# Batch 1's steps at other places among the scores of the second attention

## The diff under test

Four things move: TensorE's steps of batch 1 stand at other score numbers; the projection of row group 2 (`project(1, 0)`) stands among the last scores of the first attention, in bank 3; the banks 0 and 1 hold scores only from pair 32 on (24 before); the scale of the queries enters as a bias of ScalarE's exponential, so batch 0's queries are read by VectorE straight from PSUM, and the first query operand's copy is VectorE's. Cut to its core:

```diff
-            return m % 2 if m < 24 else (m - 24) % 3
+            return m % 2 if m < 32 else (m - 32) % 3
@@ TensorE, last scores of attention 1
-                        if first + 10 <= h < first + 14:
-                            mlp_first(2, 0, h - first - 10)
-                        if h - first in (4, 5, 6, 8, 9):
-                            keep_warm(2 if h - first in (5, 9) else 1, branch_bank(3, 0))
+                        if h - first in (4, 5):
+                            keep_warm(1, branch_bank(3, 0))
+                        if h == first + 6:
+                            project(1, 0)
+                        if h == first + 8:
+                            keep_warm(1, first_bank(2, 0))
+                        if h in (first + 9, first + 11, first + 13):
+                            mlp_first(2, 0, (h - first - 9) // 2)
+                        if h == first + 13:
+                            pe.wait_ge(s["b_exp"], NE)
+                            mlp_first(2, 0, 3)
@@ TensorE, between_attentions
-                        pe.wait_ge(s["b_exp"], NE)
-                        project(1, 0)
-                        keep_warm(4, 3)
@@ TensorE, attention 2
-                            if m == 26:
+                            if m == 34:
-                            if e == 3:
-                                batch1_second(0)
-                                batch1_second(1)
-                            if e == 5:
-                                batch1_second(2)
-                                batch1_second(3)
-                            if e == 9:
+                            if e in (3, 7):
+                                batch1_second((e - 3) // 2)
+                                batch1_second((e - 3) // 2 + 1)
+                            if e == 11:
                                 center(6, 1)
-                            if e == 13:
+                            if e == 17:
                                 variance(6, 1)
-                            if e == 19:
+                            if e == 23:
                                 queries_and_keys(1)
-                            if e in (25, 27):
-                                block_sum(1, (e - 25) // 2)
-                            if e == 31:
+                            if e in (27, 29):
+                                block_sum(1, (e - 27) // 2)
+                            if e == 41:
                                 l3_values(1)
@@ VectorE
+                    if (b, t) == (0, 0):
+                        V.scalar_tensor_tensor(out=xn[:, 0, :], in0=ps[:, 4, :], scalar=v1("l3_bq"), in1=lnv[:, 0, :],
+                                               op0=ALU.add, op1=ALU.mult).then_inc(s["qf"], 1)
+                    elif t == 0:
+                        dv.wait_ge(s["rot"], 1)
+                        V.tensor_tensor(xn[:, 1, :], xn[:, 1, :], lnv[:, 1, :], ALU.mult).then_inc(s["qf"], 1)
-                    V.tensor_scalar(qmul[:, 2:3], qmul[:, 1:2], ROOT_LN_SCALE, None, ALU.mult).then_inc(s["q_scale"], 1)
+                    dv.wait_ge(s["selected"], 1)
+                    V.tensor_scalar(osb[0][:].bitcast(F32R), ps[:, 4, :], 1.0, None, ALU.mult).then_inc(s["q_hi"], 1)
+                            if n == 5:
+                                clamp(1, 0)
                             if n == 6:
-                                for t in range(2):
-                                    clamp(1, t)
-                            if n == 8:
-                                for t in range(2):
-                                    scaled(1, t)
+                                clamp(1, 1)
+                                scaled(1, 0)
                             if n == 9:
+                                scaled(1, 1)
+                            if n == 11:
                                 values(1)
@@ ScalarE
-                    A((lnv, rstd)[t][:, b, :], (xc, sq)[t][:, b, :], ACT.Exp, scale=-0.5).then_inc(s["nrm"], 1)
+                    A((lnv, rstd)[t][:, b, :], (xc, sq)[t][:, b, :], ACT.Exp, scale=-0.5,
+                      bias=qmul[:, 1:2] if t == 0 else 0.0).then_inc(s["nrm"], 1)
-                    A(xn[:, b, :], ps[:, (4, 0)[b], :], ACT.Identity, bias=v1("l3_bq")).then_inc(s["rot"], 1)
+                    if b == 1:
+                        A(xn[:, 1, :], ps[:, 0, :], ACT.Identity, bias=v1("l3_bq")).then_inc(s["rot"], 1)
-                    first_operand(0)
-                            if n == 5:
+                            if n == 6:
                                 square(6, 1)
-                            if n == 7:
+                            if n == 8:
                                 root(6, 1)
-                            if n == 15:
-                                for t in range(2):
-                                    inverse_norm(1, t)
+                            if n == 14:
+                                inverse_norm(1, 0)
+                            if n == 20:
+                                inverse_norm(1, 1)
```

More of the change, by code:

```diff
@@ L165, in build @@
         bk_exp = sb("bias_k_exp", [P, TT, T])
-        qmul = sb("qmul", [P, 3])
+        qmul = sb("qmul", [P, 2])
         warm = sb("warm", [P, T], mybir.dt.bfloat16)
@@ L199, in build @@
         s_warm = sem("warm_zeros")
-        s_ones, s_qmul = sem("ones_rows"), sem("scale_clipped")
+        s_ones, s_qmul = sem("ones_rows"), sem("head_scale")
         att = []
@@ L211, in build @@
                     "qkv", "rot", "hi", "lo", "split_w0", "split_w1", "selected", "selected_hi", "first", "v_mm", "v_ready",
-                    "proj", "qf") + (("b1_out", "b1_rot") if a == 0 else ("qsum", "t1", "t2", "nrm", "q_scale", "ln"))}
+                    "proj", "qf") + (("b1_out", "b1_rot") if a == 0 else ("qsum", "t1", "t2", "nrm", "ln", "q_hi"))}
         BOUNDED = 2
@@ L270, in branch_bank @@
         def branch_bank(k, b):
-            return {(3, 0): 3, (3, 1): 1, (4, 0): 2, (4, 1): 0}.get((k, b), b)
+            return {(3, 0): 3, (3, 1): 3, (4, 0): 2, (4, 1): 0}.get((k, b), b)
         def center_bank(n, b):
@@ L278, in variance_bank @@
         def variance_bank(n, b):
-            return {(5, 0): 5, (6, 0): 3, (5, 1): 0, (6, 1): 0}.get((n, b), 2 + b)
+            return {(5, 0): 5, (6, 0): 4, (5, 1): 0, (6, 1): 0}.get((n, b), 2 + b)
         def first_bank(m, c):
-            return (6, 3, 5, 4, 1, 7, 0, 1)[c] if m == 2 else 4 + c % 4
+            return (6, 4, 5, 0, 1, 7, 0, 1)[c] if m == 2 else 4 + c % 4
         def max_bank(p):
@@ L526, in block_sum @@
                 if b == 1 and t == 0:
-                    pe.wait_ge(att[1]["rot"], 2)
+                    pe.wait_ge(att[1]["rot"], 1)
                 mm(ps[:, ((3, 2), (0, 7))[b][t], :], blocks, (xc, sq)[t][:, b, :],
@@ L962, in scaled @@
                     dv.wait_ge(s["nrm"], n + 1)
[L963 to L968, removed]
+                    if (b, t) == (0, 0):
[4 more added lines that the diff above has]
+                        V.tensor_tensor(xn[:, 1, :], xn[:, 1, :], lnv[:, 1, :], ALU.mult).then_inc(s["qf"], 1)
+                    else:
+                        V.scalar_tensor_tensor(out=qs[:, b, :], in0=ps[:, (5, 1)[b], :], scalar=ROOT_LN_SCALE,
+                                               in1=rstd[:, b, :], op0=ALU.mult, op1=ALU.mult).then_inc(s["qf"], 1)
                 def first_operand(t):
-                    dv.wait_ge(s["selected_hi"], t + 1)
+                    if a == 1 and t == 0:
+                        dv.wait_ge(s["q_hi"], 1)
+                    else:
+                        dv.wait_ge(s["selected_hi"], t + 1 if a == 0 else 1)
                     V.scalar_tensor_tensor(out=(qg[0][:], kfirst[:])[t], in0=osb[t][:], scalar=v1(("q_low", "k_low")[t]),
@@ L1009, in attention @@
                     norm(5, 1)
-                    dv.wait_ge(s["q_scale"], 1)
-                    V.tensor_scalar(qmul[:, 2:3], qmul[:, 1:2], ROOT_LN_SCALE, None, ALU.mult).then_inc(s["q_scale"], 1)
-                    dv.wait_ge(s["q_scale"], 2)
                     for t in range(2):
                         scaled(0, t)
+                    dv.wait_ge(s["selected"], 1)
+                    V.tensor_scalar(osb[0][:].bitcast(F32R), ps[:, 4, :], 1.0, None, ALU.mult).then_inc(s["q_hi"], 1)
                     for t in range(2):
@@ L1341, in inverse_norm @@
                     act.wait_ge(s["ln"], n + 1)
-                    A((lnv, rstd)[t][:, b, :], (xc, sq)[t][:, b, :], ACT.Exp, scale=-0.5).then_inc(s["nrm"], 1)
+                    if t == 0:
+                        act.wait_ge(s_qmul, 2)
+                    A((lnv, rstd)[t][:, b, :], (xc, sq)[t][:, b, :], ACT.Exp, scale=-0.5,
+                      bias=qmul[:, 1:2] if t == 0 else 0.0).then_inc(s["nrm"], 1)
                 def high(t):
@@ L1381, in attention @@
                     values(1)
-                    act.wait_ge(s_qmul, 1)
-                    A(qmul[:, 1:2], qmul[:, 0:1], ACT.Exp).then_inc(att[1]["q_scale"], 1)
                 else:
```

(2 more changed lines are left out.)

## The computation

```python
# block 2 (L2), after its attention
x = x + gate_msa[:, None, :] * out            # out = attention @ Wo
xn = layer_norm(x, norm2_g, norm2_b) * (1 + scale_mlp[:, None, :]) + shift_mlp[:, None, :]
x = x + gate_mlp[:, None, :] * (jax.nn.gelu(xn @ W1, approximate=False) @ W2)
# block 3 (L3), H = 16 heads of 8
h = _ln(x) * (s1 + 1.0) + sh1
q, k, v = split(h @ qkv_w.T + bias)
sm = jnp.exp(jnp.minimum(scale_mul, MAX_SCALE_MUL))
q = q * jax.lax.rsqrt(jnp.sum(q * q, -1, keepdims=True).clip(1e-24)) * sm
k = k * jax.lax.rsqrt(jnp.sum(k * k, -1, keepdims=True).clip(1e-24))
attn = softmax(q @ k.T + attn_bias)
x = x + (attn @ v @ proj_w.T + proj_b) * g1   # then layer norm and MLP
```

## Baseline

| | |
|---|---|
| time, median of 3 | 346.54 us |
| profiled execution: time / span | 344.36 / 342.4 us |
| granted TensorE clock | 0.985 |
| busy TensorE / VectorE / ScalarE / GpSimd | 294.4 / 226.8 / 231.3 / 53.6 us |
| 208 to 216 us: TensorE / VectorE / ScalarE busy, clock | 7.95 / 2.98 / 7.47 us, 1.00 |
| 216 to 225 us | 6.21 / 7.51 / 6.18 us, 0.94 |
| 225 to 235 us | 7.63 / 5.67 / 4.50 us, 0.88 |
| 235 to 245 us | 7.33 / 4.37 / 6.36 us, 1.00 |
| 245 to 255 us | 8.99 / 8.31 / 9.16 us, 1.00 |
| 255 to 265 us | 9.13 / 10.00 / 7.27 us, 1.00 |
| 285 to 295 us | 10.00 / 9.95 / 8.79 us, 1.00 |

### Profiler output for the unedited kernel

One profiled execution on the slowest core, in us unless ns is written; L12 is line 12 of the kernel. 1 busy time (PEld: TensorE's weight loads), 2 busy tenths in 40 slices (PEclk: granted clock), 3 DMA queues, 4 the chain that ended last, 5 costly groups with the idle time before them and its releaser, 6 DMA issues. The chain is left out here.

```text
span 342.4 us, 4085 instructions
## 1 busy us (share of the span) xinstructions
PE 294.4 (86%) x1446; PEld 119.5 (35%) x1452; DVE 226.8 (66%) x251; ACT 231.3 (68%) x354; POOL 53.6 (16%) x43
## 2 busy tenths in 40 slices
PE   8789999899877777777899989776898899997886
PEld 3556533334222212222323434212334344443232
DVE  2873387678988879889340136656689999994201
ACT  5558676525488888888777659765696798982280
POOL 9400330128200000000000104210037000000300
PEclk9999899989999999999999999989999999999999
DMA  7930900051510220120000004410013620000001
GB/s 244 423 153 17 349 3 0 23 173 66 186 52 15 64 63 22 45 64 4 1 2 2 0 0 133 130 61 0 0 60 127 184 63 0 2 0 0 0 3 67
DMA packets 10472, 23.98 MB, mean 70 GB/s; under 512 B 1680, under 2 KB 1808, under 8 KB 9936
## 3 DMA queue, kind: packets, MB, share of 16 engines
q1 hardware_dynamic: 10448, 23.66, 20.4%
HBM read 17.50 MB, written 8.13 MB: 75 GB/s over the span
## 5 line engine op out<-in xcount | busy, mean ns | idle before, releaser
L1484 ACT ACTIVATE prob<-ps 128x512 f32<-128x512 f32 x128 | 70.0, 595 | 23.1 <-PE ps L589 20.6
L1109 DVE TENSOR_TENSOR prob<-prob,bias_k_exp 128x2048 f32<-128x2048 f32 x32 | 73.8, 2342 | 17.2 <-ACT prob L1460 16.7
L1027 DVE TENSOR_REDUCE mx<-ps 128x2 f32<-128x1024 f32 x64 | 76.8, 1222 | 12.3 <-PE ps L574 12.3
L1460 ACT ACTIVATE prob<-ps 128x1024 f32<-128x1024 f32 x64 | 63.1, 1026 | 20.0 <-PE ps L623 11.9
L642 PE MATMUL ps<-prob,vx 128*32 128x512 f32 x512 | 68.9, 611 | 2.0 <-DVE prob L1109 1.9
L589 PE MATMUL ps<-qg,kg 32*128 32x512 f32 x112 | 28.0, 488 | 17.0 <-ACT prob L1484 15.7
L623 PE MATMUL ps<-qg,kg 128*128 128x512 f32 x112 | 37.2, 436 | 2.1 <-DMA kg<-split_k 1.7
L623 PEld LDWEIGHTS ps<-qg,kg 128*128 128x128 f32 x112 | 18.1, 188 | 29.9 <-ACT prob L1460 16.1
L589 PEld LDWEIGHTS ps<-qg,kg 32*128 32x128 f32 x112 | 11.1, 181 | 49.3 <-ACT prob L1484 36.8
L574 PE MATMUL ps<-kg,qg 32*128 32x512 f32 x112 | 28.0, 495 | 0.3
L1576 POOL TENSOR_SCALAR state_b<-state,gate_b 128x512 f32<-128x512 f32 x8 | 12.7, 1587 | 86.1 <-DVE state L947 86.0
(11 more groups left out here) (197 smaller groups left out, 369.8 us busy)
## 6 DMA issues: line engine op xcount, KB each, us to landing
qg<-split_q SPq DMA_DIRECT2D x14, 256.0 KB, 2.7
kg<-split_k SPq DMA_DIRECT2D x56, 64.0 KB, 2.4
weights<-weights_in SPq DMA_DIRECT2D x1, 2116.0 KB, 14.1
weights<-weights_in SPq DMA_DIRECT2D x1, 1536.0 KB, 9.5
bias_k<-bias_by_key SPq DMA_DIRECT2D x1, 1024.0 KB, 17.5
weights<-bias_by_query SPq DMA_DIRECT2D x1, 1024.0 KB, 4.9
split_q<-rows_q SPq DMA_DIRECT2D x2, 512.0 KB, 7.8
split_k<-rows_k SPq DMA_DIRECT2D x2, 512.0 KB, 8.3
```

The lines of the kernel that those rows point to most:

```text
L1027: V.tensor_reduce(dst, ps[:, max_bank(p):max_bank(p) + 2, :], AX.X, ALU.max).then_inc(s["a_max"], 1)
L1109: V.tensor_tensor(four, four, bk_exp[:, kt, :].unsqueeze(1).to_broadcast([P, HG, T]), ALU.mult).then_inc(s["dv_biased"], 1)
L1460: A(prob[:, 2 * n % NPROB:2 * n % NPROB + 2, :], score_pair(n), ACT.Exp).then_inc(s["b_exp"], 2)
L1484: A(prob_of(e), ps[:, score_bank(v, e), :], ACT.Exp).then_inc(s["b_exp"], 1)
```

## Forecast, written ahead of the run

VectorE was taken to bound the second attention, with idle time to recover. 346.5 us less 5.5 for its gaps, less 0.5 between the attentions, the new wait inside the first term, gave about 340.5 us, range 335.5 to 345.5.

## On the chip

The kernel now needs 3.0% less time.

| | before | after |
|---|---|---|
| time, median | 346.85 us (344.9 to 352.1, 4 runs) | 335.73 us (333.52 to 337.62, 4 runs) |
| ratio, 95% interval | | 0.9695 (0.9603 to 0.9787) |
| profiled execution: time / span | 344.36 / 342.4 us | 337.62 / 335.8 us |
| granted clock | 0.985 | 0.975 |
| VectorE idle ahead of its products by the bias | 17.2 us | 5.3 us |

The account below looks back on a forecast made before the run.

Parts of the forecast that it names:

- VectorE bounds the stretch, and its idle time is what can be had: Second attention: VectorE has about 83 us of work in 93 us from first product to last; the missing time is idle.
- Roughly half to two thirds of the 9.9 us, say 5.5 us: Second attention: share of VectorE's idle time ahead of three products expected to go as TensorE's batch 1 steps move later.
- the three large gaps: Early in the second attention: VectorE idle 3.46, 3.11 and 3.36 us ahead of three products, 9.9 us together.
- The gap between the attentions, 0.5 us: Between the attentions: the projection leaving TensorE's queue saves about 0.5 us; the shorter way through the query's scale adds nothing.
- Group 4 with perhaps a microsecond of new wait: Second attention, scores' group 4: twelve to fourteen microseconds to its staging fit under six products, perhaps a microsecond of new wait.
- The rival, 349 us, that the waits move elsewhere and the clock falls further: Second attention: two score bank sets, later key staging, fewer warming matmuls move waits, clock under 0.88; 349 us, no own chance.

## Afterwards

### Why the prediction was right in its direction and main mechanism and short in size

- **Main cause, shown.** The kernel went from 346.85 to 335.73 us (ratio 0.9695, 0.9603 to 0.9787) because TensorE no longer stands, in program order, before steps of batch 1 whose operand is not ready while it could feed scores. With only the places of those steps and their banks changed the kernel took 335.29 us; with everything else of the change and the places as before it took 346.5 us (ratio 0.9991). VectorE, the bound of the second attention, was idle for 17.2 us ahead of its products by the bias before, 5.3 us after, and 5.0 us with the places alone; over 4 us of each stand ahead of the first product. In the trace, scores stood behind a block sum (the matmuls that sum the squares of queries and keys by head) that waited 2.43 us for ScalarE. This agrees with the Trainium skill, "TensorE: Matmul & The Clock Gate", section "Step-by-step: what each phase is for", by which matmuls stay in the order of the program. Places and banks were always moved together, and what the banks alone do is not shown.

- **VectorE bounds the stretch, and its idle time is what can be had.** Right. The products kept their length (2342 ns before, 2366 ns after) and the time followed the idle time ahead of them: in the experiments 19.7 us of it goes with 346.5 us, and 5.0 us with 335.3 us. The prediction's account of the idle time was short, though: it put VectorE's work at about 83 of the 93 us from the first product to the last, and the trace has it busy for 80.4 us, so 12.9 us were idle and not 10.

- **"Roughly half to two thirds of the 9.9 us, say 5.5 us".** This is the step that missed, by its size. From the first product to the last three the places alone saved 10.9 us, about twice the term. Three things were wrong in it. It supposed that a step moved back keeps a third or more of its wait; the waits of TensorE at steps of batch 1 were 8.7 us before, 0.41 us with the places alone and 0.23 us after. It took the three large gaps and not the smaller ones, which went too (the largest, 1.69 us, stood ahead of the ninth product). And it put the gaps down to waits alone. After the first waits TensorE's granted clock fell to 0.82 and 0.61 between 222 and 228 us, and its matmuls took about 1.6 us longer there, nearly half of the first gap of 3.46 us. With the places alone the clock is 1.00 there, and this went too. Waits and slower matmuls make 10.3 us before, beside 10.9 us saved. How much the clock gives back in other executions stays open, as each kernel has one profile.

- **Why nearly all of it went.** The late steps bring most: with only the projections, the block sums, the values and what follows them on the other engines moved, the kernel took 339.76 us (ratio 0.9773). With only the MLP products, the centering and the variance moved, about 1.6 us came (ratio 0.9953): the first gap went, but the projections to queries and keys, left where they were, still waited 2.04 us, and the clock now fell at them, so that the next gap grew from 3.11 to 4.76 us. From the first product to the last three, both together save 10.9 us, against 2.0 and 6.6 us for each by itself; the fall of the clock, in both kernels with half of the moves and not in the one with all, has most of the difference. The consumers count for less: with TensorE's places alone two executions took 337.0 and 337.27 us, and the stretch was 3.3 us longer than with all places. TensorE waited 3.2 us more for free score banks there, 2.31 us of it behind four steps in a row on ScalarE, 2.4 us.

- **The gap between the attentions, 0.5 us.** The traces agree: from the last values of the first attention to the first product it is 28.02 us before (188.98 to 217.00) and 27.57 us after (192.26 to 219.83), 0.45 us less. The other profiles say the same: 27.57 us in the two other kernels with this part of the change, 28.01 or 28.02 us in the four without it. Which piece of it saves the 0.45 us, the moved projection or another, was not tried. In the time it cannot be told: the ratio of everything but the places is 0.9991 with an interval of 0.9936 to 1.0045.

- **Group 4 with perhaps a microsecond of new wait.** The length of the way was right, and the new wait was not. The keys are ready for TensorE 13.0 us after their scaling starts (249.97 to 263.00), within the twelve to fourteen that were forecast. TensorE waits 0.81 us for them, but before it waited 1.67 us: the wait became shorter. Before, the keys' steps on GpSimd stood behind those of the queries, and the way took 16.4 us (253.17 to 269.61); now the queries' are done before. VectorE, the bound, is idle for 0.46 us before and 0.43 us after at its next gap behind this point, so here nothing was gained or lost.

- **The rival, 349 us, that the waits move elsewhere and the clock falls further.** Most of the waits went and a part moved: TensorE's waits at steps of batch 1 fell from 8.7 to 0.23 us, and its waits for a free score bank in the second attention grew from 0.3 to 2.4 us. The clock did fall between 219 and 225 us (0.76 and 0.67 granted, the lower level of 1.2 GHz for part of it, after TensorE was busy 2.23 of 3 us), and four matmuls there took 3.45 us instead of 1.98. That is 1.5 us, about what the fall at 222 to 228 us had cost before (0.82 and 0.61), and far from the 11 us that would have undone the gain. With the four warming matmuls that the change drops (extra work whose result nothing reads) put back, the clock held, yet the time, 335.46 us, is the same within its noise.

- **The point and the range.** 340.5 us was forecast, 335.73 us measured, just inside the range of 335.5 to 345.5; 6 us of gain was forecast and 11.1 measured. That it lies inside is luck: the margin is 0.23 us, and the four executions span 333.52 to 337.62 us. The chance of 0.42 for faster by over 2% was too low, for the same reason as the term.

### What to carry to other kernels

When one engine works through its queue in order, add up every wait that it has at side work, small ones too, and set each step so far back that its operand is there; where the bound engine starves behind those waits, nearly the whole sum can come back, as it did here. Look at the granted clock behind each wait as well: part of a gap can be matmuls at the lower level, which went with the wait. Move the consumers with the producer, and do not put several steps of side work in a row on the engine that frees the buffers. When half of such a rearrangement brings little, see whether a gap or a fall of the clock has only moved on before giving it up. A transfer that waits for the side work should be checked for slack first; here a way of 13 us to the first keys left TensorE 0.81 us to wait, less than before.

### What was not expected of the hardware

GpSimd's steps take two and a half to four times as long beside VectorE's products. The subtraction that makes the low part (128x512) took 1.27 us where no product ran and 3.20 to 3.22 us under them, and the cast 0.61 us and 2.60 to 2.68 us. The step that adds a gated bias to the state took 1.56 us, and 5.65 us under three products. The timeline after, GpSimd:

```profile
197.85 1.56 POOL L1621 TENSOR_SCALAR state_b<-state,gate_b 128x512 f32<-128x512 f32 x1 [106.46 <-DVE state L948]
...
211.34 1.27 POOL L1599 TENSOR_TENSOR hid<-xn,hid 128x512 fp32r<-128x512 f32 x1
...
224.55 5.65 POOL L1621 TENSOR_SCALAR state_b<-state,gate_b 128x512 f32<-128x512 f32 x1 [10.03 <-DVE state L948]
...
244.62 3.20 POOL L1599 TENSOR_TENSOR hid<-xn,hid 128x512 fp32r<-128x512 f32 x1
```

VectorE paid a little too: three products take 8.20 us beside such steps and 6.84 us without them. The Trainium skill, "SBUF — State Buffer", section "SBUF: two separate sides", says that the two engines share a port pair, and that a VectorE step with two inputs in SBUF or a GpSimd step beside it holds the pair for its whole instruction while the other is blocked. The trace agrees in part: both engines are slower beside each other, and the 1.9 to 2.1 us added to the subtraction and the cast stay under the 2.29 us of one product. But the step on the state gained 4.1 us, more than one product, so a single wait for one product to end does not explain it, and what does was not tried. The longer subtraction and cast made up about 4 us of the 13 us from the keys' scaling to group 4.
